# Where the last four images' h is stored from, when image 1 is loaded, and who makes image 0's additions at the end of a loop

**Profiler page.** How to read it: one execution, slowest core, us unless ns; L and a number is a source line. 1 busy time by engine, 2 the same in 40 slices (tenths; PEclk the granted TensorE clock), 3 DMA queues, 4 the chain that set the end, 5 groups by cost and what they waited for, 6 DMA issues and landing times.

```text
span 5025.9 us, 71669 instructions
## 1 busy us (share of the span) xinstructions
PE 4756.7 (95%) x23730; PEld 2275.8 (45%) x23730; DVE 3509.2 (70%) x4720; ACT 4000.8 (80%) x5028; POOL 2677.6 (53%) x1847
## 2 busy tenths in 40 slices
PE   4999999959999999999999899999999999998899
PEld 2444444414544444554444344444444444443344
DVE  5777777557777777777777677777777777776554
ACT  2677766648888888888888788888888888886665
POOL 0444444356656666566656665666656655564332
PEclk8999999969999999999999999999999999999999
DMA  2111110034455454555455645545455545545332
GB/s 42 36 60 40 39 39 29 20 60 62 73 75 75 73 75 73 75 75 74 73 75 75 95 72 75 75 73 75 73 75 74 74 73 75 75 73 89 93 78 58
DMA packets 2194309, 338.62 MB, mean 67 GB/s; under 512 B 2176288, under 2 KB 2188864, under 8 KB 2188864
## 3 DMA queue, kind: packets, MB, share of 16 engines
q1 hardware_dynamic: 2192448, 318.47, 39.6%
q10 hardware_dynamic: 1792, 19.27, 1.4%
HBM read 49.74 MB, written 39.22 MB: 18 GB/s over the span
## 4 chain that ended last, share of the span: by engine, by line
PE 72%; POOL 2%; DVE 2%; issue 1%; DMA 1%; ACT 1%; SPq 0%; POOLq 0%; DVEq 0%
PE pu L1027 16%; PE pu L1022 16%; PE pr L1022 16%; PE pr L1027 16%; PE pz L1061 3%; PE pr L1374 2%; PE pz L1380 1%; PE pu L1380 1%; DVE field L1476 1%; POOL field L921 1%; PE pr L1385 1%; POOL quotients L1129 1%; DMA field<-field 0%; DMA field<-ha_scratch 0%; SPq L976 0%
## 5 line engine op out<-in xcount | busy, mean ns | idle before, releaser
L1129 POOL TENSOR_TENSOR quotients<-field,y 128x812 f32<-128x812 f32 x600 | 1156.4, 1927 | 1313.2 <-ACT y L1086 1312.4
L1022 PE MATMUL pu<-quotients,mb 128*64 128x406 f32 x4800 | 966.6, 515 | 26.3 <-DVE field L1202 26.3
L1022 PE MATMUL pr<-field,ma 128*64 128x406 f32 x4800 | 947.3, 508 | 38.8 <-DVE quotients L1195 19.3
L1202 DVE TENSOR_TENSOR field<-field,pu 128x406 f32<-128x406 f32 x1200 | 638.6, 574 | 481.3 <-PE pu L1027 470.9
L1027 PE MATMUL pu<-quotients,mb 128*64 128x406 f32 x4800 | 965.6, 515 | 0.0
L1027 PE MATMUL pr<-field,ma 128*64 128x406 f32 x4800 | 944.1, 506 | 0.0
L1195 DVE SCALAR_TENSOR_TENSOR quotients<-pr,quotients 128x812 f32<-128x812 f32 x600 | 602.6, 1004 | 463.7 <-POOL quotients L1129 455.9
L1082 ACT ACTIVATE y<-pr,cst 128x812 f32<-128x812 f32 x600 | 559.0, 932 | 319.8 <-PE pr L1027 319.7
L1022 PEld LDWEIGHTS pu<-quotients,mb 128*64 128x64 f32 x4800 | 402.4, 135 | 464.1 <-issue 426.0
L1022 PEld LDWEIGHTS pr<-field,ma 128*64 128x64 f32 x4800 | 392.8, 135 | 483.1 <-issue 409.6
L1190 DVE SCALAR_TENSOR_TENSOR pr<-pr,y 128x812 f32<-128x812 f32 x600 | 602.7, 1004 | 6.9 <-ACT y L1086 6.9
(11 more groups left out here) (177 smaller groups left out, 5139.2 us busy)
## 6 DMA issues: line engine op xcount, KB each, us to landing
field<-field SPq DMA_DIRECT2D x1152, 210.2 KB, 4.9
xb_scratch<-xp SPq DMA_DIRECT2D x8, 1218.0 KB, 8.1
field<-xb_scratch SPq DMA_DIRECT2D x64, 152.2 KB, 7.5
field<-ha_scratch SPq DMA_DIRECT2D x8, 1218.0 KB, 12.3
xin<-in_x ACTq DMA_DIRECT2D x8, 1176.0 KB, 7.4
x<-in_x SPq DMA_DIRECT2D x8, 1176.0 KB, 8.6
x_scratch<-x SPq DMA_DIRECT2D x8, 1176.0 KB, 5.6
field<-x_scratch SPq DMA_DIRECT2D x8, 1176.0 KB, 8.6
```

The source lines that it names most:

```text
L1022: nc.tensor.matmul(banks[half, i], middle(i)[:, half], moving(i, 0), start=True, stop=True, skip_group_check=True)
L1129: P.tensor_tensor(nu[:, (b * PAIRS + k) % NUB, :, :, 0:IA], x[:, b, pair(k)].rearrange("p g (j i) -> p g j i", i=IA), y[:, (b * PAIRS + k) ...
L1202: V.tensor_tensor(item, item, pu[:, i, 0:NA].rearrange("p (j w) -> p j w", w=ROW), ALU.mult).then_inc(update_used, 1)
```

**Timings so far.**

| what | us |
|---|---|
| measured time, median of 3 (5031.97 to 5037.93) | 5032.37 |
| profiled execution, its own time | 5027.69 |
| its span, first to last instruction | 5025.9 |
| PE busy, share of the span | 4756.7 (95%) |
| DVE busy, share of the span | 3509.2 (70%) |
| first and last start of an addition of h (L1476) | 4618.0 and 4950.6 |
| one addition of h on VectorE, mean at the end of the loop: 6.60 / 16 | 0.413 |
| one 96x448 product of GpSimd in the tail (L1452), mean | 0.93 |
| image 0: first Ln of ScalarE's `norm` starts (L1421) | 4654.94 |
| image 0: its first Gelu starts (L1432), right behind ScalarE's `norm` and a table load | 4668.51 |

**Reference program.**

```python
def nnmf_conv(x, w):                 # 6 groups of 16 channels, 3 x 3 taps
    x = x / jnp.maximum(x.sum(axis=1, keepdims=True), EPS)
    h = jnp.full(..., 1.0 / cout)
    def step(h, _):                  # 25 times
        recon = conv2d(h, wt, HEADS)
        nu = x / jnp.maximum(recon, EPS)
        h = h * conv2d(nu, wp, HEADS)
        h = h / jnp.maximum(h.sum(axis=1, keepdims=True), EPS)
        return (h, None)
    ...
x = x + nnmf_conv(jnp.maximum(x_norm, EPS), Wc)
y = x.transpose(0, 2, 3, 1)
yn = layernorm_last(y, g2, b2)
hid = jax.nn.gelu(yn @ w_fc1 + b_fc1, approximate=False)
y = y + (hid @ w_fc2 + b_fc2)
```

**Change tried.**

- `hs_third`, a third place for h, lies over the `x` of the loop (the tail's `sq` begins at the same address). Turn `TURNS - 3` goes there, after GpSimd's last read of `x`; turn `TURNS - 2` goes to `hs` and waits only for the store of `TURNS - 4`. The last three stores have semaphores of their own.
- SyncE issues image 1's two loads after the store of `TURNS - 3` and ahead of the stores of the last two turns.
- Image 0's additions: GpSimd makes six (after the total of turn `TURNS - 2`), VectorE ten, after the last pair of the last turn and not after its first.
- TensorE makes the last turn's total ahead of image 0's `ctr` products. VectorE copies those out ahead of the normalisation of turn `TURNS - 2`.
- GpSimd's squares of image 0 wait for the store of `TURNS - 3`; the first write of `o` waits for the store of `TURNS - 1` alone.

```diff
+    M["hs_third"] = part(128, f, HW + NPOS * NA, G * NA, "p (g n) -> p g n", g=G)
...
+    def stored_from(m):
+        return {TURNS - 3: M["hs_third"], TURNS - 1: M["hs_last"]}.get(m, hs)
...
     def sync: (end)
         slots(sp, step)
+        load_next(sp)
         store(TURNS - 2, IMG - 2)
         store(TURNS - 1, IMG - 1)
+        sp.wait_ge(hs_stored, LOADS * (B - 3))
+        for i in (3, 2, 1):
+            sp.wait_ge(late_stored[TURNS - i], LOADS)
...
     def tensor: (end)
         slots(pe, step)
+        total(TURNS - 1, IMG - 1)
         centre_first(pe)
-        total(TURNS - 1, IMG - 1)
...
     def gpsimd: step
         def step(m, b, k):
             if k == 0:
                 turn(total, m, b, -1, True)
+            if isinstance(m, int) and m == TURNS - 1 and k == 0:
+                add_first(nc.gpsimd)
             turn(recon, m, b, 1, k)
...
     def vector: normalise, step and end
-                if k == 0 and m < TURNS - 1:
-                    wait(dve, hs_stored, LOADS * (m // HALF * IMG + b))
-                to = hs_last if m == TURNS - 1 else hs
+                if k == 0 and m == TURNS - 3:
+                    dve.wait_ge(nu0_ready, PAIRS * TURNS)
+                elif k == 0 and m < TURNS - 1:
+                    wait(dve, hs_stored, LOADS * (m // HALF * IMG + b - (m == TURNS - 2)))
+                to = stored_from(m)
...
-            if isinstance(m, int) and m == TURNS - 1 and k == 0:
-                add_first(dve)
+            if isinstance(m, int) and m == TURNS - 1 and k == PAIRS - 1:
+                add_first(nc.vector)
...
         slots(dve, step)
+        copy_first(dve)
         for k in range(PAIRS):
             normalise(TURNS - 2, IMG - 2, k)
-        copy_first(dve)
         total(TURNS - 1, IMG - 1)
...
     tail
+    POOL_ADDS = 3
...
+    def load_next(sp):
+        for name in ("x3", "ha"):
+            load_part(sp, 1, name)
+
     def sync(sp):
-        with sp.Fori(1, B) as b:
+        with sp.Fori(2, B) as b:
...
+        pool.wait_ge(*loop["third_stored"])
         norm(0, 0)
...
         for n, (r, q) in enumerate(A_POS):
+            if isinstance(b, int) and b == 0 and (n < POOL_ADDS) != (eng is nc.gpsimd):
+                continue
```

More of the change, by code:

```diff
@@ L135, in _ @@
                 def _(sp):
-                    loop["sync"](sp, rest["load"])
+                    loop["sync"](sp, rest["load"], rest["load_next"])
                     rest["sync"](sp)
@@ L150, in _ @@
                 def _(pool):
-                    loop["gpsimd"](pool)
+                    loop["gpsimd"](pool, rest["add"])
                     rest["gpsimd"](pool)
@@ L893, in nnmf @@
     y = sb("y", [128, 2, 2, NB])
-    hs, hs_last = sb("hs", [128, G, NA]), M["hs_last"]
+    hs = sb("hs", [128, G, NA])
+    def stored_from(m):
+        return {TURNS - 3: M["hs_third"], TURNS - 1: M["hs_last"]}.get(m, hs)
     turned, mb_ready = sem("turned"), sem("mb_ready")
@@ L898, in nnmf @@
     hs_stored = sem("hs_stored")
+    late_stored = {TURNS - i: sem(f"late_stored{i}") for i in (3, 2, 1)}
     zeros_set, start_set, h_upper, h_lower = sem("zeros_set"), sem("start_set"), sem("h_upper"), sem("h_lower")
@@ L957, in nnmf, with sync @@
     LOADS = 16 * NPOS
-    def sync(sp, load_first):
+    def sync(sp, load_first, load_next):
         def load(b, image):
@@ L976, in store @@
                     sp.dma_start(ha_d[m // HALF * IMG + b].rearrange("(g c) p n -> p c g n", c=GC)[n],
-                                 (hs_last if m == TURNS - 1 else hs)[q * GC:(q + 1) * GC, :, :]).then_inc(hs_stored, 16)
+                                 stored_from(m)[q * GC:(q + 1) * GC, :, :])\
+                        .then_inc(late_stored.get(m, hs_stored), 16)
         def double(m, b, k):
@@ L1120, in scalar, with gpsimd @@
         total(TURNS - 1, IMG - 1)
-    def gpsimd(pool):
+    def gpsimd(pool, add_first):
         P = nc.gpsimd
@@ L1274, in nnmf @@
     return dict(sync=sync, tensor=tensor, scalar=scalar, gpsimd=gpsimd, vector=vector,
-                nu_ready=(nu_ready, PAIRS * TURNS), pu_used=(update_used, G * TURNS),
-                pz_used=[(norm_ready, PAIRS * (TURNS - 1)), (norm_ready, PAIRS * TURNS)], hs_stored=(hs_stored, LOADS))
+                nu_ready=(nu_ready, PAIRS * TURNS), h_normalised=(norm_ready, PAIRS * (TURNS - 3)), pu_used=(update_used, G * TURNS),
+                pz_used=[(norm_ready, PAIRS * (TURNS - 1)), (norm_ready, PAIRS * TURNS)], hs_stored=(hs_stored, LOADS),
+                third_stored=(late_stored[TURNS - 3], LOADS), last_stored=(late_stored[TURNS - 1], LOADS))
 def tail(nc, ctx, M, loop, Wt, x3_d, ha_d, out):
@@ L1339, in load_part @@
         else:
-            stored, each = loop["hs_stored"]
-            sp.wait_ge(stored, each * (b + 1))
+            if isinstance(b, int):
+                stored, each = loop["hs_stored"]
+                sp.wait_ge(stored, each * (b + 1))
             sp.dma_start(ha.rearrange("c p n -> c (p n)"), ha_d[b].rearrange("c p n -> c (p n)")).then_inc(ha_loaded, 16)
+    def load_next(sp):
+        for name in ("x3", "ha"):
+            load_part(sp, 1, name)
     def sync(sp):
-        with sp.Fori(1, B) as b:
+        with sp.Fori(2, B) as b:
             for name in ("x3", "ha"):
@@ L1464, in gpsimd, with add_h @@
         turns(pool, body)
-    def add_h(dve, b, parity):
-        dve.wait_ge(x3_loaded, 16 * b + 16)
-        dve.wait_ge(ha_loaded, 16 * b + 16)
+    def add_h(eng, b, parity):
+        eng.wait_ge(x3_loaded, 16 * b + 16)
+        eng.wait_ge(ha_loaded, 16 * b + 16)
+        if eng is nc.gpsimd:
+            used, n = loop["h_normalised"]
+            eng.wait_ge(used, n)
         if not isinstance(b, int) or b > 1:
-            dve.wait_ge(o_ready, NCH * (b - 1))
+            eng.wait_ge(o_ready, NCH * (b - 1))
         x4 = x3.rearrange("p (j r i q) -> p r q j i", r=AR, i=IA, q=2 * AC)
@@ L1474, in add_h @@
         for n, (r, q) in enumerate(A_POS):
+            if isinstance(b, int) and b == 0 and (n < POOL_ADDS) != (eng is nc.gpsimd):
+                continue
             for at, col in ((0, 1 + q), (IA + 1 - q, (3, 0)[q])):
-                nc.vector.tensor_tensor(y4[:, r, col], x4[:, r, col], h4[:, n, :, at:at + IA], ALU.add).then_inc(y_ready, 1)
+                eng.tensor_tensor(y4[:, r, col], x4[:, r, col], h4[:, n, :, at:at + IA], ALU.add).then_inc(y_ready, 1)
     def centred(dve, b, parity):
@@ L1501, in output @@
                 if isinstance(b, int) and b == 0:
-                    stored, each = loop["hs_stored"]
-                    dve.wait_ge(stored, each * B)
+                    dve.wait_ge(*loop["last_stored"])
             dve.wait_ge(w2_full, NCH * b + c + 1)
@@ L1509, in body @@
             if not ends(b):
-                add_h(dve, b + 1, 1 - parity)
+                add_h(nc.vector, b + 1, 1 - parity)
                 centred(dve, b + 1, 1 - parity)
@@ L1522, in tail @@
     return dict(sync=sync, tensor=tensor, scalar=scalar, gpsimd=gpsimd, vector=vector, centre=centre,
-                load=lambda sp, name: load_part(sp, 0, name), add=lambda dve: add_h(dve, 0, 0),
+                load=lambda sp, name: load_part(sp, 0, name), load_next=load_next, add=lambda eng: add_h(eng, 0, 0),
                 copy=lambda dve: centred(dve, 0, 0))
```

**Predicted.** A chain with TensorE mostly idle, VectorE waiting for stores and image 1's load, was taken as the bound; earlier update, norm and loads bring image 1's ctr forward, 25 to 30 us off 5032.37: 5005 us, 8 in 10 between 4999 and 5014.

**Effect.** Change in run time: -0.5%.

The changed kernel takes 5007.53 us (median of 5 runs, 5004.57 to 5013.69) against 5032.37 us (5031.08 to 5037.93) before: 24.8 us less, a ratio of 0.995 with a 95% interval of 0.9935 to 0.9965.

The account below looks back on a forecast made before the run.

Parts of the forecast that it names:

- The main cause: Between loop and tail, VectorE's waits of 6.23 and 7.41 us for stores out of hs were to go.
- The deciding event: Start of image 1's ctr, 4684.37 us before, was to decide the time and come at about 4654 to 4659 us.
- The last update: At the loop's end, no longer behind the additions, it was to end near 4621 us.
- the copies of image 0's ctr: On VectorE after ten additions ending near 4626 us, the copies were to end near 4631.5 us.
- The end of image 0's norm: ScalarE's norm was to end near 4646 us, so VectorE finishes image 0 near 4647.5 instead of 4668.5 us.
- The loads: Image 1's loads, issued near 4628 us after eight stores, were to land at about 4642 to 4646 us.
- what stays behind image 1's ctr: From ctr of image 1 to that of image 2, the 46.5 us were to stay.
- The additions: VectorE's ten additions behind the last update, at 0.413 us each, were to end near 4626 us.
- The bad case: Loads, stores and GpSimd's additions collide, image 0's norm and image 1's loads end as before, extra waits add: about 5036 us.

**Why the prediction was right.**

The forecast was 5005 us in a range of 4999 to 5014 us, and faster; the measured time is 5007.53 us. The direction, the mechanism and the place of the gain held. Several terms of the sum were too small, so that image 1's ctr, put at 44 to 49 us after the first update of the last turn, came at 49.1 us, at the late edge, and the gain, put at 25 to 30 us, was 24.8 us.

- **The main cause.** The end of the loop was a chain in which VectorE waited for DMAs: 6.23 and 7.41 us for stores out of the one buffer `hs`, and 9.18 us for image 1's h, whose load stood behind the last stores. In the changed kernel VectorE has none of the three waits. Between the first update of the last turn and the end of the last normalisation VectorE is idle for 9.3 us where it was 23.6 us, with nearly the same work (22.8 against 24.3 us). Image 1's ctr starts 49.1 us after that first update where it was 74.6 us. Built up in one order, the early load took 11.4 us off the start of image 2's ctr, the additions made later and six of them on GpSimd 10.0 us more, the third place for h with the new order of ctr, total and copies 3.3 us more. The waits are not worth their length: with the third place taken back the first wait had its full 6.23 us again, and image 2's ctr came 0.9 us later.
- **The deciding event was rightly chosen.** The prediction said that the start of image 1's ctr decides and that all behind it is regular. It comes 25.5 us earlier, and the time fell by 24.8 us. VectorE's work for image 0 and image 1's load are two chains, and the later one sets the additions of image 1. With only the loads put back behind the stores the kernel took 5019.79 us, and image 0's norm still ended 43.0 us after the first update; with only the early load put into the kernel before it took 5021.98 us against 5030.77. Both chains had to be shortened.
- **The last update: as forecast.** It was put at 4621 us on the time scale of the trace of before, 11.2 us after the first update; measured 11.1 us. That it is so close is in part luck: TensorE's products behind the first update ran at the lower clock in this trace (2.98 us), and with the order alone put back, where they took 1.63 us, the last update ended at 9.6 us.
- **First mis-sized term: the copies of image 0's ctr.** They were put 5.5 us behind the additions (ended near 4631.5, which is 21.7 us); they took 8.5 us and end 25.3 us after the first update. The other 0.6 us of the 3.6 are the additions. TensorE sets the pace: seven products are fourteen matmul records, which took 7.77 us. The second and third copy followed the one before by 1.49 and 1.46 us, the last five took 3.63 us together. The granted clock was 0.50, the lower of the two levels, from 4637 to 4642 us of the trace and 0.99 from 4642 to 4645 us; further on eight such records took 3.01 us at the full clock, so fourteen would have taken 5.3 us, and the lower clock cost 2.5 us. The Trainium skill, "TensorE: Matmul & The Clock Gate", section "What's actually happening", says that the gated clock is the default and activity releases it; the trace agrees, as this stretch began at the lower clock behind a pause of 2.67 us and reached the full one within its products.
- **The end of image 0's norm** was put at 4647.5 us, 37.7 us after the first update, and came at 42.4 us: 3.6 us of the 4.7 were there at the end of the copies, and 1.0 us more is the `var` product of the fourth chunk at the lower clock (1.78 us for its two records, against 0.75 us further on), which ScalarE waited for.
- **The loads** were to be issued near 4628 us, 18 us after the first update; the first was issued at 17.7 us. They were to land 32 to 36 us after the first update, just ahead of VectorE. The h load took 12.9 us and landed at 31.6 us, and VectorE's additions began at 42.3 us without a wait: the margin was over 10 us.
- **Second mis-sized term: what stays behind image 1's ctr.** It was taken as 46.5 us to image 2's ctr, as before; it is 47.3 us. That is 0.8 us given back, all of it in the six `w1` records behind ctr (3.20 against 2.37 us). The 46.5 us of before already held ctr records at the lower clock. The regular stretch is 44.0 us, and it was had in the three kernels where TensorE came into image 1's ctr with a pause of 0.3 us or none (43.8, 43.8 and 44.1 us); there the lower clock had come earlier, in the ten `w1` records ahead of ctr, which took 5.7 to 7.3 us against 4.03 us.
- **The additions.** GpSimd's six took 4.08 us, 0.68 us apart where VectorE's follow one another at 0.41 us, and GpSimd was idle behind them for 1.26 us, so they held nothing up. VectorE's ten took 4.87 us and not 4.1. One of them took 1.25 us, beside an operation of GpSimd.
- **The bad case** (chains that end where they did, 5036 us) did not come; the loads, in a stretch that moved 217 to 228 GB/s with the stores, landed before VectorE was there. GpSimd's squares did wait for the third store, 1.2 us beyond the first copy, and nothing on the chain waited for them.

What was not foreseen is how unevenly the parts count. With the third place for h taken back alone the additions of image 1 started 3.2 us later, with the order alone ctr came no later, with both 6.6 us later. With all additions put back alone it came 2.8 us later, although the same move is worth 10.0 us at image 2's ctr in a kernel that stores from one buffer: there the late additions also fill the second wait for a store (7.63 us with the additions early, 2.68 us with them late).

**What to carry to other kernels.**

At a seam between two phases, look at the queue that issues the transfers in order: one load issued behind stores that wait for the last results makes the next phase start a store and a load late, however early its operands were ready. Count a seam from an event at its beginning, since an untouched stage ahead of it can shift a single trace by more than the effect. And price a step by the engine that sets its pace at the clock that it has there: products at this seam ran in part at the lower clock, and behind a pause of 2.0 us the next phase took 3.2 us more. Parts that fill the same gap can't be priced by taking them out one at a time.

**What the runs showed of the hardware.**

- **Behind a pause of 2.0 us the next products took 3.2 us more.** In the changed kernel image 1's ctr starts after a pause of 2.00 us. Its windows (length, PE, PEld, DVE, ACT and POOL busy, granted clock, DMA share, GB/s):

```profile
4658.00:4668.00 10.00, 8.18 (x20) 3.62 (x18) 8.80 (x19) 9.61 (x17) 3.02 (x3) 0.94 0.40 93
4668.00:4677.00 9.00, 7.36 (x11) 3.26 (x12) 3.45 (x7) 1.03 (x3) 2.79 (x3) 0.62 0.73 173
4677.00:4690.00 13.00, 12.42 (x34) 5.20 (x33) 7.42 (x12) 9.44 (x16) 7.47 (x8) 1.00 0.29 71
```

  Six ctr records took 4.79 us there and 2.50 us for image 2; with the six `w1` records behind them (3.20 against 2.25 us) that is 3.2 us, the whole difference between 47.3 and 44.05 us. A longer pause cost no more: 4.79 us for the six records behind 11.14 us in the kernel before and behind 13.77 us with the loads put back. Behind pauses of 1.99 us, with the order or the additions put back, they took 4.72 and 4.79 us; with a pause of 0.28 us or none, 2.50 and 2.25 us.

  The length of the pause alone does not settle it. The update products behind the first update of the last turn follow a pause of 2.2 to 2.3 us in all eight traces and took 2.98 us in two of them, 2.69 us in one and 1.62 or 1.63 us in five.

- **An addition on VectorE took 1.25 us beside an operation of GpSimd.** The timeline of the changed kernel in the stretch of the ten additions:

```profile
4632.85 1.00 POOL L1162 TENSOR_TENSOR field<-field 128x406 f32<-128x406 f32 x1
4632.98 1.25 DVE L1505 TENSOR_TENSOR field<-field 96x196 f32<-96x196 f32 x1
```

  The median addition takes 505 ns, this one 1.25 us. The Trainium skill, "SBUF — State Buffer", section "SBUF: two separate sides", says that a VectorE operation with two SBUF inputs and a GpSimd operation that reads SBUF take a shared pair of ports in turn, each for its whole length. The trace agrees: the addition ends 0.38 us after GpSimd's operation. The same skill, "Trainium Architecture — The Big Picture", section "The five engines, in one table", calls GpSimd 2 times slower than VectorE for streaming elementwise work; here it is 720 against 505 ns an addition, 1.4 times, and 0.68 against 0.41 us from one addition to the next, 1.6 times, and the measurement decides.

- **What shifts the traces against each other lies ahead of the loop.** In the eight traces (before, after and six experiments) the loop's first reconstruction starts between 1081.2 and 1092.9 us, with the same code ahead of it; from there to the first update of the last turn all need 3527.5 to 3528.9 us. Why the first stage varies stays open.
